# Reordering the fused attention stage of a graph network: edge-type masks before the numerator scan, message product before the inverse turns, priorities before the output product

## What was changed

VectorE masks the keys of the next group at the end of a step, between the denominator scan and the numerator scan. TensorE runs the message product ahead of the inverse turns, and the product of priorities ahead of the output product. ScalarE widens the inverse after its copies of the turned sources and destinations. No arithmetic is added or removed.

```diff
 # VectorE
-    def edges_masked(b, par, begin, end):
+    def edges_masked(b, par):
 ...
-    def sums(b, par):
+    def weights(b, par):
         take(dve, ex_ok, 2)
         weighted = ch.mark(V.tensor_tensor(pm[:], grow[:], ps_m[:], ALU.mult))
         V.tensor_tensor_scan(es[par][:], fade[:], grow[:], es[1 - par][:, GE - 1:GE], ALU.mult,
                              ALU.add).then_inc(es_ok, 1)
+        return weighted
+
+    def numerators(b, par, weighted):
         ch.until(weighted)
         ch.link(V.tensor_tensor_scan(nm[par][:], fade[:], pm[:], nm[1 - par][:, GE - 1:GE], ALU.mult,
                                      ALU.add))
 ...
     def step(i, s):
-        if here:
-            edges_masked(*here, 1, 2)
         if before:
             shares(*before)
-        if here:
-            edges_masked(*here, 2, ETYPES)
         if after:
             nodes_masked(*after)
 ...
         if here:
-            sums(*here)
+            weighted = weights(*here)
+        if after:
+            edges_masked(*after)
+        if here:
+            numerators(*here, weighted)
             ch.until(carried)
 # ScalarE
-        if near(i, s, -1):
-            take(act, inv_rows_ok)
-            A.activation(inv_wide ...).then_inc(inv_wide_ok, 1)
         if after:      # sT[0] copy
 ...
         if after:      # dT[0] copy
 ...
+        if near(i, s, -1):
+            take(act, inv_rows_ok)
+            A.activation(inv_wide ...).then_inc(inv_wide_ok, 1)
 # TensorE
         if before:
             take(pe, es_ok)
             shares(before[1])
-            take(pe, inv_wide_ok)
-            turn(ps_a, tiles(inv_wide[:])).then_inc(inv_ok, 1)
         if here:
             take(pe, k_masked, 3)
         if new:
             codes_turned(new[1])
         if here:
             by_type(ps_m, ra, kT, m_ok)
+        if before:
+            take(pe, inv_wide_ok)
+            turn(ps_a, tiles(inv_wide[:])).then_inc(inv_ok, 1)
+        if after:
+            b, par = after
+            take(pe, d_masked, 2)
+            pe.wait_ge(links_in[par], 32 * b + 32)
+            nc.tensor.matmul(ps_p[:], pri[:], onehot[par][:], start=True, stop=True).then_inc(pri_ok, 1)
         if before:     # output product (h_ok, a_ok)
 ...
         if here:       # head sums (prod_ok, l_ok)
 ...
         if after:
-            b, par = after
-            take(pe, d_masked, 2)
-            pe.wait_ge(links_in[par], 32 * b + 32)
-            nc.tensor.matmul(ps_p[:], pri[:], onehot[par][:], start=True, stop=True).then_inc(pri_ok, 1)
             by_type(ps_q, wk, dT, q_ok)
```

More of the change, by code:

```diff
@@ L1628, in shares @@
                         V.reciprocal(inv_rows[:], ps_a[:, 0:TG * HEADS]).then_inc(inv_rows_ok, 1)
-                    def edges_masked(b, par, begin, end):
[L1631 to L1634, removed]
+                    def edges_masked(b, par):
+                        dve.wait_ge(links_in[par], 32 * b + 32)
+                        take(dve, k_copied)
+                        for t in range(1, ETYPES):
                             V.scalar_tensor_tensor(out=kT[t][:], in0=links[par][:, 1, :], scalar=float(t),
@@ L1772, in step @@
                         newest, old = near(i, s, 3), near(i, s, -2)
-                        if near(i, s, -1):
-                            take(act, inv_rows_ok)
-                            A.activation(inv_wide[:].rearrange("p (k r) -> p k r", r=HD),
-                                         inv_rows[:].unsqueeze(2).to_broadcast([P, TG * HEADS, HD]), ACT.Copy)\
-                                .then_inc(inv_wide_ok, 1)
                         if after:
@@ L1789, in step @@
                             A.activation(dT[0][:], ps_d[:], ACT.Copy).then_inc(d_copied2, 1)
+                        if near(i, s, -1):
+                            take(act, inv_rows_ok)
+                            A.activation(inv_wide[:].rearrange("p (k r) -> p k r", r=HD),
+                                         inv_rows[:].unsqueeze(2).to_broadcast([P, TG * HEADS, HD]), ACT.Copy)\
+                                .then_inc(inv_wide_ok, 1)
                         if new:
```

## The program it belongs to

```python
kqv = typed_linear(x, ntype, W_kqv)             # 3 node types
k_e, q_e, v_e = kqv[src], kqv[dst], kqv[src]
a  = (edge_typed(k_e, etype, rel_att) * q_e).sum(-1) * rel_pri.T[etype] / sqrt(D)
m  = edge_typed(v_e, etype, rel_att)            # 4 edge types, the same product
ex = exp(a - segment_max(a, dst)[dst]); attn = ex / segment_sum(ex, dst)[dst]
h  = relu(typed_linear(segment_sum(m * attn, dst), ntype, W_a))
x  = layernorm(x + h)
```

## Baseline

| what | value |
|---|---|
| measured, median | 5518.77 us |
| profiled execution, own time | 5508.79 us |
| its span in the profile | 5507.1 us |
| 3005 to 3105 us: PE, DVE, ACT busy | 85.11, 86.28, 65.36 us |
| 3005 to 3105 us: granted clock | 0.93 |
| 3105 to 3205 us: DVE busy, granted clock | 84.49 us, 0.90 |
| three key masks in one step (VectorE, 3008.25 and 3009.02) | 0.69 + 1.22 us |
| from one `b_lg` to the next, 2999.50 to 3019.09 | 19.59 us |
| idle before `b_lg` in the fused stage | 41.0 us in 48 waits |
| shares on TensorE at 3006.90; output product at 3015.17; its head sums at 3017.92 | 1.02; 2.92; 1.02 us |

### Profiler output for the unedited kernel

The page is one execution under the profiler, slowest core; times in us unless marked ns, Lnnn a source line. Parts: engine busy times, 40 slices in busy tenths (PEclk is TensorE's granted clock), DMA queues, the critical chain, the costliest instruction groups (busy, mean ns, idle before and its releaser), DMA issues. The chain is left out here.

```text
span 5507.1 us, 70078 instructions
## 1 busy us (share of the span) xinstructions
PE 2735.2 (50%) x12793; PEld 1768.7 (32%) x12793; DVE 3627.6 (66%) x13358; ACT 2229.9 (40%) x4741; POOL 3165.9 (57%) x3076
## 2 busy tenths in 40 slices
PE   0000000077787786555555888888722377771111
PEld 0000000044455554333333444444412255551111
DVE  6767655466788787555555888888656577763333
ACT  0000000055566565333334666666545466651111
POOL 5667537655554554777775333433155477766776
PEclk9755555599999999777777999999855599995555
DMA  4565131022466897666653444444345465652332
GB/s 71 99 127 106 9 9 3 16 75 77 124 169 161 145 166 146 120 123 121 117 108 96 108 110 110 113 110 107 69 127 142 127 170 167 170 160 79 90 92 74
DMA packets 944538, 593.81 MB, mean 108 GB/s; under 512 B 195727, under 2 KB 864053, under 8 KB 944424
## 3 DMA queue, kind: packets, MB, share of 16 engines
q1 hardware_dynamic: 624778, 429.98, 27.1%
q0 software_dynamic: 118400, 109.99, 13.7%
q10 hardware_dynamic: 201296, 53.20, 6.1%
HBM read 416.97 MB, written 264.73 MB: 124 GB/s over the span
## 5 line engine op out<-in xcount | busy, mean ns | idle before, releaser
L1559 POOL DMA_INDIRECT b_rows<-node_ext,b_stage x400 | 405.0, 1012 | 585.4 <-POOLq L78 461.5
L1221 POOL DMA_INDIRECT h_rows<-e_rows,h_stage x400 | 406.3, 1016 | 244.8 <-POOLq L78 110.8
L344 PE MATMUL ps_dh<-dxT,w1s 128*128 128x512 f32 x784 | 448.8, 702 | 87.3 <-PEq L78 86.8
L353 PE MATMUL ps_do<-w2s,dh 128*128 128x128 f32 x3136 | 406.2, 283 | 0.0
L1237 POOL DMA_INDIRECT node_ext<-h_outr,h_stage_add x200 | 318.8, 1594 | 132.3 <-POOLq L78 81.6
L353 PEld LDWEIGHTS ps_do<-w2s,dh 128*128 128x128 f32 x3136 | 368.8, 193 | 47.6 <-issue 47.6
L331 ACT ACTIVATE dh<-ps_dh,b1s 128x512 f32<-128x512 f32 x392 | 268.4, 686 | 196.8 <-ACTq L78 196.2
L1475 POOL DMA_INDIRECT m_xs<-x_rows,m_stage x200 | 199.2, 996 | 255.5 <-POOLq L78 205.2
L320 ACT ACTIVATE dn<-dx,db,dr 128x128 f32<-128x128 f32 x784 | 322.4, 481 | 22.9 <-ACTq L78 22.3
L545 POOL DMA_INDIRECT rec_src<-rb_moved,rb_stage x200 | 198.3, 992 | 192.4 <-POOLq L78 134.7
L1221 POOL DMA_INDIRECT h_rows<-node_ext,h_stage x200 | 199.5, 997 | 158.7 <-POOLq L78 94.9
(11 more groups left out here) (401 smaller groups left out, 9067.4 us busy)
## 6 DMA issues: line engine op xcount, KB each, us to landing
dx<-in_x SPq DMA_DIRECT2D x196, 256.0 KB
out<-dy SPq DMA_DIRECT2D x196, 256.0 KB, 2.1
node_ext<-in_x ACTq DMA_DIRECT2D x50, 1000.0 KB, 8.4
e_rows<-h_outr SPq DMA_DIRECT2D x100, 256.0 KB
h_keep<-keep_src SPq DMA_DIRECT2D x150, 128.0 KB
h_e1r<-e_rows SPq DMA_DIRECT2D x50, 256.0 KB, 4.4
h_e2r<-e_rows SPq DMA_DIRECT2D x50, 256.0 KB, 5.4
src_x<-b_normal SPq DMA_DIRECT2D x50, 256.0 KB
```

The costliest lines, as they stand in the source:

```text
L344: nc.tensor.matmul(ps_dh[c][:], w1s[:, c * D:(c + 1) * D], dxT[s][:], start=True, stop=True)\
L353: last = nc.tensor.matmul(ps_do[:, j * P:(j + 1) * P], dh[s][:, c, j * P:(j + 1) * P], w2s[:, c, :], start=False, stop=(j == TG - 1 and c ...
L1221: gp.indirect_dma_start(rows[s][:, j, :], None, table, bass.IndirectOffsetOnAxis(ap=stage[s][:, j:j + 1], axis=0), bounds_check=bound, oob ...
L1559: gp.indirect_dma_start(rows[par][:, k, j, :], None, node_ext[0:N], bass.IndirectOffsetOnAxis(ap=stage[par][:, k, j:j + 1], axis=0), bound ...
```

## Forecast, written ahead of the run

VectorE and TensorE were taken to bound the fused stage in turn; 50 steps going from 20.47 to 19.95 us would gain 26 us, of which some 24 were taken: 5495 us, range 5480 to 5560.

## Measured

The kernel now needs 2.2% more time.

The changed kernel took 5639.23 us (four runs, 5632.87 to 5649.53) against 5518.11 us before (four runs): slower, ratio 1.0222 (95% interval 1.0202 to 1.0242). The profiled execution took 5632.87 us, its span is 5631.2 us.

The account below looks back on a forecast made before the run.

Parts of the forecast that it names:

- the clock holds in all steps: Fused stage: TensorE keeps full clock in all 50 steps, each going from 20.47 to 19.95 us, gaining 26 us.
- the idle time behind the shares: TensorE, before the message product: earlier key masks cut this wait from 2.07 to 2.24 us to about 1.1 us.
- give nothing themselves: Priorities product on TensorE: its old place was beside the logits, not ahead of them, so moving it gains nothing.
- A step at full clock: Fused stage: 19.59 us before the change, growing by some 0.35 us to 19.95 after it.
- the turns behind the product: Inverse turns after the message product: head multiplication near 3013.35 instead of 3013.01, a step growing by some 0.35 us.
- The rival: Fused stage: clock still falls in half the steps, logits 1.7 us later in 26, about 5571 us; slower overall: chance 0.26.
- 24 us of gain: Whole kernel: of 26 us gained if the clock holds in all steps, some 24 were taken, giving 5495 us.
- fit into the wait for the masked heads: Priorities product ahead of the output product: it was to run while TensorE waits for the masked heads.

## Review

### Why the prediction was wrong

The forecast was 5495 us, with a range of 5480 to 5560; the kernel took 5639.23.

- **Main cause.** The lower clock of TensorE, brought on by a longer wait of that engine ahead of the shares (the denominators turned to rows). With TensorE's idle time filled by unused matmuls and the clock at 1.00, the kernel before took 19.80 us a step and the changed one 19.91; unfilled they took 20.47 and 22.86. By the starts of the logits over 49 steps, the clock cost 32.7 us before and 144.2 us after, a difference of 111.5 of the 116.9 us by which the stage grew.
- **The step that failed: "the clock holds in all steps".** The forecast took it from one gap: the idle time behind the shares was to shrink to 1.1 us, and it did shrink, from between 1.9 and 2.6 us to between 0.5 and 0.9. The gap ahead of the shares had no term in that sum. It grew from 0.27 to 1.5 us, and the message product went from slow in 26 of 49 steps to slow in all 49. The shares between the two waits, eight matmuls with results of 128x4, take 1.0 us, and the clock fell all the same.
- **The sentence behind it: priorities "give nothing themselves".** That was said of moving their product ahead of the output product. In its old place, between the head sums and the query product, it took 1.1 us of the time in which TensorE otherwise waited for the denominators. With it alone put back into the changed kernel, the wait ahead of the shares was 0.27 us again, the message product was slow in 7 of 49 steps, and the time was that of the kernel before (5507.21 against 5503.36 us, ratio 1.0003). With it alone moved in the kernel before, that wait was 1.52 us, 49 of 49 message products were slow, and the time rose by 1.14%. The masks and the turns without it cost 0.03%, which is nothing within the interval, so the whole 2.2% is more than the sum of the parts.
- **Why the parts amplify.** With the inverse turns behind the message product, what that product loses delays the head multiplication: VectorE waited 2.5 us there in each step. Before, the turns came first, and VectorE worked on masks and heads while the slow product ran. Measured against the filled kernels, the message products of the kernel before were 56.7 us longer and 32.7 us of it reached the stage; the message and output products of the changed one were 150.7 us longer and 144.2 us of it did.
- **Two sizes were off, and they cancelled.** A step at full clock was put at 19.59 us before, and the turns behind the product at 0.35 us more, 19.95 in all. The 19.59 is a single step, one of the shorter kind: steps last 19.6 and 20.2 us in turn with the clock at 1.00, 19.80 in the mean. The order added 0.11 us to that mean, for 19.91. That the sum for a full clock came out so near is luck.
- **The rival was named and undersized.** It had the clock fall in half of the steps, for the right reason (the longer wait ahead of the shares), and gave 5571 us. The message product was slow in all of them, and in 27 of 50 steps the output product was slow too, behind a wait of 1.25 us that was not counted (41.3 us in all).
- **What held.** If the clock holds, the forecast was 24 us of gain; the changed kernel with filling, at clock 1.00, was 28 us faster than the kernel before (5491.83 against 5520.24), by the cancelling sizes named above. The priorities did fit into the wait for the masked heads: ahead of the output product TensorE waited 2.40 us without them, and 1.25 us behind their 1.12 us.

The Trainium skill, TensorE: Matmul & The Clock Gate, section "What's actually happening", says that "the default state is throttled, and activity releases the throttle". The trace agrees: unused matmuls raised the granted clock of the changed kernel from 0.85 to 1.00 in the same stretch (3705 to 3805 us). Its section "HAM oscillation — how this bites in real kernels" tells of a kernel in which every tile starts at the lower clock, since the wait ahead of it comes round each time; here the wait of 1.5 us ahead of the shares came round in each step, and all 49 message products ran at the lower clock in part (4.8 to 6.5 us, where 3.6 is full clock).

### What to carry to other kernels

Before a small matmul is moved on TensorE, ask what it does for the clock where it stands: one that is off the chain may be what keeps the engine from waiting. Look at every wait around a short stretch of matmuls, and not only at the one that the change shortens, and price both outcomes of the clock. Take the length of a step from many steps: where the loop body holds two, one step alone may be the shorter kind. When a product is put in front of what other engines wait for, its duration at the lower clock is the one to plan with, unless the trace shows that it never gets it.

### What the runs showed of the hardware

- The full clock was lost without any single long idle stretch: with waits of about 1.5 us ahead of 1.0 us of shares and 0.5 to 0.9 us behind them the message product was slow in all 49 steps of the changed kernel, while with 0.27 and 0.90 us (priorities put back) it was slow in 7 of 49.
- Extra work sped a kernel up: two unused matmuls of 512 columns a step made the kernel before 0.45% faster (5493.17 against 5520.24 us, ratio 0.9955), while four of them made it 0.40% slower (5523.44 against 5503.36 us, ratio 1.0040), since they outgrew the gap.
- A float32 matmul of 512 columns is recorded as two (three extra ones as "x6") and took some 0.87 us at full clock (2.58 us for three, 1.80 us for two), twice the 0.43 us that had been counted.
